# Cross attention: four slots for the probabilities instead of two

## The diff under test

The tile `probs` gets four slots instead of two, the slot of a step is its number modulo four, and the waits on `pv_done` that were written for two slots are written for four. ScalarE may thus write the probabilities of a step as soon as the products of four steps before are done, instead of two. The copy of the output and the loads of the next batch wait for the same products as before, since the semaphore starts at 4 instead of 2.

```diff
-    PV_STEPS = NG * NKT
+    PV_STEPS, SLOTS = NG * NKT, 4
...
-        probs = sb("probs", [P, 2, HG, S])
+        probs = sb("probs", [P, SLOTS, HG, S])
...
-                        sp.wait_ge(pv_done, b * PV_STEPS + ((g + 1) * NKT + 2))
+                        sp.wait_ge(pv_done, b * PV_STEPS + ((g + 1) * NKT + SLOTS))
...
-                              probs[0:r, (g * NKT + j) % 2, hh, :], start=j == 0, stop=j == NKT - 1)
+                              probs[0:r, (g * NKT + j) % SLOTS, hh, :], start=j == 0, stop=j == NKT - 1)
...
-            act.sem_inc(pv_done, 2)
+            act.sem_inc(pv_done, SLOTS)
...
-                act.wait_ge(pv_done, b * PV_STEPS + (g * NKT + 2))
+                act.wait_ge(pv_done, b * PV_STEPS + (g * NKT + SLOTS))
...
-                        act.activation(probs[0:r, step % 2, hh, :], bank[0:r, :], ACT.Exp).then_inc(s_sems[1], 1)
+                        act.activation(probs[0:r, step % SLOTS, hh, :], bank[0:r, :], ACT.Exp).then_inc(s_sems[1], 1)
...
-            act.wait_ge(pv_done, B * PV_STEPS + 2)
+            act.wait_ge(pv_done, B * PV_STEPS + SLOTS)
```

## The computation

```python
scores = jnp.einsum('bhqd,bhkd->bhqk', q, k) / jnp.sqrt(jnp.float32(D_K))   # 16 heads of 16
scores = jnp.where(mask, scores, jnp.float32(-1000000000.0))
attn = jax.nn.softmax(scores, axis=-1)
out = jnp.einsum('bhqk,bhkd->bhqd', attn, v)
```

## Baseline

| what | before |
|---|---|
| median of 3 runs (lowest to highest) | 3133.93 us (3130.89 to 3141.12) |
| profiled execution, its time | 3131.76 us |
| its span | 3130.1 us |
| TensorE matmuls busy, whole span | 2748.4 us (88%) |
| VectorE busy | 2043.3 us (65%) |
| ScalarE busy | 1756.9 us (56%) |
| exponentials of cross attention (L1018) | 859.8 us in 1664, mean 602 ns |
| row maxima of cross attention (L1042) | 966.2 us in 1536, mean 684 ns |
| products of cross attention (L892), mean of one record | 617 ns |

### One profiled run, no edit

One profiled execution on the slowest core, in us unless ns is written; L12 is line 12 of the kernel. 1 busy time (PEld: TensorE's weight loads), 2 busy tenths in 40 slices (PEclk: granted clock), 3 DMA queues, 4 the chain that ended last, 5 costly groups with the idle time before them and its releaser, 6 DMA issues. The chain is left out here.

```text
span 3130.1 us, 50035 instructions
## 1 busy us (share of the span) xinstructions
PE 2748.4 (88%) x16582; PEld 1577.9 (50%) x16582; DVE 2043.3 (65%) x4877; ACT 1756.9 (56%) x3180; POOL 320.1 (10%) x144
## 2 busy tenths in 40 slices
PE   5888799999999999999976675588888899999999
PEld 4666433333333333333334554344443788887887
DVE  3454788888888888888417776578777433333332
ACT  3544177777777787777734667555565122222222
POOL 2111100000000000000006777200000000000000
PEclk9999699999999999999967887799999899999999
DMA  5878913333333333332016443433334000000000
GB/s 215 316 291 291 259 33 66 67 67 73 61 61 61 61 61 61 67 67 63 4 36 208 146 137 102 111 84 82 86 81 103 21 27 27 27 27 27 25 3 14
DMA packets 113718, 283.30 MB, mean 91 GB/s; under 512 B 43843, under 2 KB 70515, under 8 KB 109555
## 3 DMA queue, kind: packets, MB, share of 16 engines
q1 hardware_dynamic: 108531, 266.23, 31.4%
q0 software_dynamic: 5008, 14.96, 1.5%
HBM read 165.30 MB, written 113.34 MB: 89 GB/s over the span
## 5 line engine op out<-in xcount | busy, mean ns | idle before, releaser
L1042 DVE TENSOR_REDUCE cross_mx<-psum 128x1 f32<-128x512 f32 x1536 | 966.2, 684 | 118.0 <-PE psum L840 103.4
L1018 ACT ACTIVATE cross_probs<-psum 128x512 f32<-128x512 f32 (+1 forms) x1664 | 859.8, 602 | 258.0 <-PE psum L892 242.4
L855 PE MATMUL psum<-cross_q_stack,cross_k_stack 50*128 50x512 f32 (+1 forms) x1248 | 536.0, 480 | 19.1 <-ACT cross_probs L1018 9.5
L840 PE MATMUL psum<-cross_k_stack,cross_q_stack 50*128 50x512 f32 (+1 forms) x1536 | 541.6, 429 | 0.4 <-DVE cross_mx L1042 0.4
L855 PEld LDWEIGHTS psum<-cross_q_stack,cross_k_stack 50*128 50x128 f32 (+1 forms) x1248 | 208.2, 183 | 482.7 <-ACT cross_probs L1018 387.7
L2045 ACT ACTIVATE expert_h<-psum 128x512 f32<-128x512 f32 x192 | 114.9, 599 | 444.7 <-PE psum L1971 444.6
L892 PE MATMUL psum<-cross_probs,cross_v_aug 128*17 128x512 f32 (+1 forms) x2496 | 339.4, 617 | 0.0
L1766 DVE CUSTOM_DVE_ANT_0 self_junk<-psum,causal_q 128x128 bf16<-128x128 f32 (+3 forms) x534 | 244.3, 487 | 65.5 <-PE psum L1637 28.9
L1749 ACT ACTIVATE self_probs<-psum 128x256 f32<-128x256 f32 (+3 forms) x512 | 196.4, 440 | 121.2 <-PE psum L1713 118.9
L840 PEld LDWEIGHTS psum<-cross_k_stack,cross_q_stack 50*128 50x128 f32 x1536 | 244.0, 188 | 8.5 <-DVE cross_mx L1042 7.0
L840 PE MATMUL psum<-kept_k,kept_q 50*128 50x512 f32 (+1 forms) x512 | 186.5, 455 | 13.1 <-DVEq L1030 12.8
(11 more groups left out here) (203 smaller groups left out, 4275.2 us busy)
## 6 DMA issues: line engine op xcount, KB each, us to landing
cross_k_stack<-scratch_k SPq DMA_DIRECT2D x144, 200.2 KB, 7.3
scratch_k<-prep_k_part SPq DMA_DIRECT2D x32, 801.0 KB, 8.7
scratch_q<-prep_q_stack SPq DMA_DIRECT2D x8, 2048.0 KB, 13.0
prep_mask_b<-mask POOLq DMA_DIRECT2D x9, 1601.0 KB, 7.1
scratch_v<-prep_v_aug SPq DMA_DIRECT2D x8, 1768.0 KB, 7.0
self_k_stack<-scratch_ks SPq DMA_DIRECT2D x36, 384.0 KB, 4.2
self_q_stack<-scratch_qs SPq DMA_DIRECT2D x36, 384.0 KB, 4.8
prep_ctx_sb<-ctx_t SPq DMA_DIRECT2D x8, 1601.0 KB, 16.1
```

Source lines behind the costliest of these rows:

```text
L840: last = mm(out, q_stack[g][half(e), r, t * P:(t + 1) * P], k_stack[g][half(e), r, lo:lo + w], start=not masked, stop=True, skip_group_che ...
L855: mm(bank[0:r, :], k_stack[g][half(hh), hh // 2, j * P:j * P + r], q_stack[g][half(hh), hh // 2, :], start=not masked, stop=True, skip_gro ...
L1018: act.activation(probs[0:r, step % 2, hh, :], bank[0:r, :], ACT.Exp).then_inc(s_sems[1], 1)
L1042: dve.tensor_reduce(mx[:, tt * HG + 2 * pair + e, c:c + 1], bank[:, 0:WIDE], AX.X, ALU.max)\
```

## Timing with the edit

Change in run time: -1.3%.

The kernel after the change took 3087.28 us (median of 4, 3086.57 to 3105.79) against 3134.95 for the kernel before beside it: ratio 0.9867, 95% interval 0.9833 to 0.9901. A second comparison of the same two kernels gave 3101.09 against 3133.67, ratio 0.9879 (0.9846 to 0.9911). It is faster by 1.2 to 1.3%.

The account below looks back on a forecast made before the run. The prediction took TensorE to set the pace in 416 cross-attention steps; 416 x 0.06 = 25 us, plus 2 us for steps with shift-row copies, gave 27 less: 3107 us, range 3080 to 3134.

Parts of the forecast that it names:

- the first exponential moves off the path: Cross-attention steps: with four slots the first exponential can run during the products, about 0.9 us earlier, freeing score banks earlier.
- TensorE sets the pace because it is busy 97 of 100 us: Cross-attention steps: TensorE, busy 97 of 100 us at full clock, was said to bound them, against VectorE 88 and ScalarE 79.
- 0.06 us a step: Cross attention: score plus maxima matmul taking 0.49 us instead of 0.43 while banks are late; 416 x 0.06 = 25 us saved.
- The 2 us that I added for ScalarE's copies of the shift rows: Cross-attention steps in which ScalarE also copies the shift rows: a further 2 us saved.
- The way to the other side that I named: Cross attention: second exponential waits for its own score, its bank may free later; 0.06 us a step lost, 3159 us; slower 0.07.

## Review

### Why the prediction was right in direction and in range

I forecast 3107 us, 27 less, with the mechanism that ScalarE need no longer wait for the products two steps back, so that the score banks come free earlier. The measured times are 3087.28 against 3134.95 us and, in a second comparison, 3101.09 against 3133.67: 47.7 and 32.6 less. The direction came from the right mechanism. That 27 lies so near the 27 to 30 us that the steps gave is partly luck, since the sum took too little for a step and too many steps, as told below.

**The main cause is the wait that was removed.** In the kernel before, the first exponential of a step could only start after the products; a bank for the next step's first score came free two exponentials later, and that score came ahead of the next products. This chain closes on itself in 0.98 + 0.14 + 1.14 + 0.43 = 2.69 us and was the step. With four slots the first exponential runs beside the products, and the next longer chain sets the step: products, second score, second exponential, first score of the next step, 0.99 + 0.53 + 0.65 + 0.43 = 2.60 us. With four slots in memory but the old wait, the kernel took 3134.77 us, the time of before; with the wait three steps back, 3091.56. Only the wait counts.

**That the first exponential moves off the path: right.** With half of it left out, the kernel before went from 2.69 to 2.60 us a regular step, and the kernel after stayed at 2.60. I expected it about 0.9 us earlier; in most regular steps it begins 0.37 us after the start of the products instead of 1.12, 0.75 earlier.

**That TensorE sets the pace because it is busy 97 of 100 us: wrong.** This step of the prediction failed. I took the time of a score with its neighbour, 0.43 us, for TensorE's own work, and only the 0.06 above it in one place for waiting. In the kernel after, with half of the second exponential left out, the same matmuls went through in 2.38 us a step, so at least 0.31 of the 2.69 was waiting, covered by matmul records whose ends are modelled. Scores that were not held up begin as little as 0.23 us apart, each with its maxima matmul beside it, though each record is longer than that; here two in the trace after:

```profile
976.01 0.39 PE L855 MATMUL psum<-kept_q,kept_k 50*128 50x512 f32 x1
976.01 0.39 PE L840 MATMUL psum<-cross_k_stack,cross_q_stack 50*128 50x512 f32 x1
...
976.24 0.39 PE L855 MATMUL psum<-kept_q,kept_k 50*128 50x512 f32 x1
...
976.25 0.39 PE L840 MATMUL psum<-cross_k_stack,cross_q_stack 50*128 50x512 f32 x1
```

The Trainium skill says in Perfetto Trace Analysis, under Identifying the Most-Contended Engine, that the busy share of matmuls is no good measure of how near TensorE is to its limit, and names the weight loads' share, beside the share of the peak rate, as a better one. The traces agree: in 650 to 750 us matmuls were busy 97.12 us and weight loads 35.92 before; with half of the second exponential left out, 690 matmuls in place of 629 ran in the same 100 us, and the two were 98.80 and 38.83.

**The size: 0.06 us a step was too little, and spread wrongly.** The difference of the two chains is 0.09 and shows in eight of 13 steps; the step in which TensorE also transposes the output lost 0.32; four steps lost nothing, three of them bound by ScalarE's own work. The 2 us that I added for ScalarE's copies of the shift rows did not show: two of the steps with these copies lost 0.09 like the others, the other two nothing. A group lost 1.06 us where I had 0.78 (13 x 0.06), and the first 31 groups went from 1157.6 to 1127.2 us in the first pair of traces and to 1130.4 in a second trace of the same kernel: 27 to 30 us.

**What I did not see: the clock in the last group.** The first two traces differ by 44.0 us (3130.1 less 3086.1): 30.4 lie in the 31 groups and 16.6 in the last group, where TensorE has only scores and products left and the granted clock was 0.51 in the trace before and 0.98 in that after; the stretch ahead gave 0.9, and what follows took 3.9 back. A further trace of the unaltered kernel after had 0.53 in the last group and 50.3 us, as long as before. The kernel before with half of its first exponential had 29.4 us from the first to the last products of that group, the kernel after with the same cut 45.6. So the change doesn't keep the clock from falling. Whether it makes the fall rarer is open. The times hint at it: 8 of the 12 executions with four slots and the wait four or three steps back lie within 9 us of their fastest (3085.60), but only 6 of the 34 with the old wait within 9 us of theirs (3114.13). I don't have the clock by stretch of each, and so it isn't shown. The two fastest are 28.5 us apart, near what the 31 groups lost.

**The way to the other side that I named did come about, but without its price.** The second exponential now does wait for its own score. It starts 0.53 us after the products; before it was 0.14 + 0.49 = 0.63 (the 0.49 is the 1.14 of two exponentials less the 0.65 of the second alone). So the bank still comes free 0.10 us earlier than before, not later.

### What to carry to other kernels

When several engines hand buffers around a ring, write down each chain that closes on itself in one step, with the lengths from the timeline; the longest is the step, and an engine that looks 97% busy may be waiting along it. Before removing a wait, compute the second longest chain too: it says how much the removal gives, here 0.09 us of 2.69 in a regular step and not more, and shortening one member of a chain by a known amount tells which chain it is. When a whole-kernel time is compared, take out the stretches that differ in granted clock first.

### What the runs showed of the hardware

TensorE's granted clock fell from 2.4 to 1.2 GHz near the start of the last group of cross attention, or within it, in some executions and not in others, with the same instructions in the same order: two traces of the unaltered kernel after show 0.98 and 0.53. The last maxima matmuls lie 22 to 23 us ahead of that group in all eight traces (at 1528.4 us in the trace of before, where the group begins at 1551.5), and from there on TensorE had scores and products alone. The group, from its first to its last products, took 45.6, 46.2, 45.6, 45.6 and 43.4 us in five traces, 29.0 and 29.4 in two and 36.1 in one. A trace in which it doesn't fall, of the kernel before with half of its first exponential:

```profile
1504.30:1538.00 33.70, 29.23 (x156) 8.58 (x155) 0.68 (x2) 22.60 (x47) 0.00 (x0) 0.97 0.02 5
```

Of the two levels, the lower one cost this group 16.6 us (45.6 less 29.0, in the two traces of the kernel after), over half of what the change gains in all the others together. What makes the clock fall in one execution and not in another wasn't tried.
